# Inverse row sums spread by ScalarE and GpSimd, row maxima taken by pairs of heads, orders laid out anew

## What was changed

Three things are changed. The inverse row sums were spread on VectorE by two 128 x 512 operations, one per half; now VectorE takes the reciprocal in place and scales the 16 numbers of a row, ScalarE writes the spread high half, and GpSimd the low one. The row maxima and their shift, taken for four heads at once, are taken for two heads at a time, and the exponentials of a pair wait only for their own pair's shift. The lists of steps of all five queues are reordered, with the new steps in them (here cut to a few lines).

```diff
 BATCH_PE = """
-    scores:0.0.0 project_v:0.0 values:-1.3.1 values:-1.3.2 project_v:0.1 scores:0.0.1 project_v:0.2 out:-1.0
-    out:-1.1 project_qk:0.1.0 out:-1.2 scores:0.0.2 project_qk:0.1.1 project_v:0.3 gate:0.0 out:-1.3 values:0.0.0
-    scores:0.1.0 gate:0.1 values:0.0.1 up:0.0 gate:0.2 values:0.0.2 up:0.1 scores:0.1.1 up:0.2 gate:0.3
-    project_qk:0.2.0 up:0.3 project_qk:0.2.1 gate:0.4 scores:0.1.2 project_qk:0.3.0 up:0.4 gate:0.5 scores:0.2.0
...
+    scores:0.0.0 values:-1.3.2 project_v:0.1 scores:0.0.1 project_v:0.2 project_v:0.3 out:-1.0 project_qk:0.1.0
+    out:-1.1 scores:0.0.2 project_qk:0.1.1 out:-1.2 values:0.0.0 out:-1.3 values:0.0.1 gate:0.0 up:0.0 scores:0.1.0
+    project_qk:0.2.0 values:0.0.2 gate:0.1 up:0.1 scores:0.1.1 gate:0.2 up:0.2 project_qk:0.2.1 gate:0.3 up:0.3
+    values:0.1.0 scores:0.1.2 project_qk:0.3.0 gate:0.4 up:0.4 project_qk:0.3.1 scores:0.2.0 gate:0.5 values:0.1.1
...
 BATCH_ACT = """
-    exp:0.0.0.0 exp:0.0.0.1 v_hi:0.0 a_hi:-1.3 p_hi:0.0.0.0 v_hi:0.1 p_hi:0.0.0.1 v_hi:0.2 exp:0.0.1.0 p_hi:0.0.1.0
-    exp:0.0.1.1 p_hi:0.0.1.1 qk_hi:0.1.0 exp:0.0.2.0 p_hi:0.0.2.0 exp:0.0.2.1 v_hi:0.3 p_hi:0.0.2.1 tanh:0.0
-    qk_hi:0.1.1 tanh:0.1 exp:0.1.0.0 p_hi:0.1.0.0 h_hi:0.0 exp:0.1.0.1 tanh:0.2 p_hi:0.1.0.1 h_hi:0.1 a_hi:0.0
...
+    exp:0.0.0.0 v_hi:0.0 exp:0.0.0.1 a_hi:-1.3 p_hi:0.0.0.0 v_hi:0.1 p_hi:0.0.0.1 v_hi:0.2 exp:0.0.1.0 exp:0.0.1.1
+    v_hi:0.3 p_hi:0.0.1.0 p_hi:0.0.1.1 qk_hi:0.1.0 exp:0.0.2.0 p_hi:0.0.2.0 exp:0.0.2.1 p_hi:0.0.2.1 inverse_hi:0.0
+    qk_hi:0.1.1 tanh:0.0 h_hi:0.0 exp:0.1.0.0 exp:0.1.0.1 tanh:0.1 p_hi:0.1.0.0 p_hi:0.1.0.1 h_hi:0.1 a_hi:0.0
+    qk_hi:0.2.0 tanh:0.2 exp:0.1.1.0 p_hi:0.1.1.0 h_hi:0.2 exp:0.1.1.1 tanh:0.3 p_hi:0.1.1.1 qk_hi:0.2.1 h_hi:0.3
...
 BATCH_POOL = """
-    qk_lo:0.1.1 join:0.0 h_lo:0.0 h_lo:0.1 a_lo:0.0 rope_sin:0.2.0 rope_add:0.2.0 h_lo:0.2 rope_sin:0.2.1
-    rope_add:0.2.1 qk_lo:0.2.0 qk_lo:0.2.1 h_lo:0.3 rope_sin:0.3.0 rope_add:0.3.0 h_lo:0.4 qk_lo:0.3.0
...
+    inverse_lo:0.0 qk_lo:0.1.1 join:0.0 h_lo:0.0 rope_sin:0.2.0 rope_add:0.2.0 h_lo:0.1 a_lo:0.0 qk_lo:0.2.0
+    h_lo:0.2 rope_sin:0.2.1 rope_add:0.2.1 qk_lo:0.2.1 h_lo:0.3 rope_sin:0.3.0 rope_add:0.3.0 h_lo:0.4
...
@@ -371,6 +378,10 @@
+        def over_heads(numbers):
+
+            return numbers[:, :, :].rearrange("p t (h o) -> p (t h) o", o=1).broadcast_to([P, TILES * GH, HD])
@@ -719,27 +730,24 @@
                 nc.vector.scalar_tensor_tensor(v[:, LO, t, :], v_bank(t), QKV_OUT, v[:, HI, t, :], ALU.mult,
                                                ALU.subtract).then_inc(v_lo, 1)
 
-            def maxima(a, r):
-                n = 3 * a + r
-                dve.wait_ge(scored, n + 1)
+            def maxima(a, r, pair):
+                n = 6 * a + 2 * r + pair
+                heads = slice(2 * pair, 2 * pair + 2)
+                dve.wait_ge(scored, 3 * a + r + 1)
                 for i, at in ROUNDS[r]:
-                    last = nc.vector.tensor_reduce(top[:, SLOT[i], :], ps_s[:, :, at:at + (i + 1) * P], AX.X, ALU.max)
+                    last = nc.vector.tensor_reduce(top[:, SLOT[i], heads], ps_s[:, heads, at:at + (i + 1) * P], AX.X, ALU.max)
                 last.then_inc(max_done, 1)
                 dve.wait_ge(max_done, n + 1)
-                nc.vector.tensor_scalar(shift_p[:, SLOTS[r], :], top[:, SLOTS[r], :], -SCORE,
+                nc.vector.tensor_scalar(shift_p[:, SLOTS[r], heads], top[:, SLOTS[r], heads], -SCORE,
                                         float(np.log(P_SCALE)), ALU.mult, ALU.add).then_inc(shift_done, 1)
 
             def inverses(a):
                 dve.wait_ge(exp_done, 6 * a + 6)
-                nc.vector.reciprocal(inverse[:, :, :], sums[:, :, :]).then_inc(inv_done, 1)
-
-                dve.wait_ge(p_turned[LO], 16 * (3 * a + 2))
-                dve.wait_ge(inv_done, a + 1)
-                spread = inverse[:, :, :].rearrange("p t (h o) -> p (t h) o", o=1).broadcast_to([P, TILES * GH, HD])
-                nc.vector.tensor_scalar(inverse_s[HI], spread, I_SCALE, None, ALU.mult).then_inc(inv_hi, 1)
-                dve.wait_ge(inv_hi, a + 1)
-                nc.vector.scalar_tensor_tensor(inverse_s[LO], spread, I_SCALE, inverse_s[HI], ALU.mult,
-                                               ALU.subtract).then_inc(inv_lo, 1)
+
+                dve.wait_ge(inv_lo, a)
+                nc.vector.reciprocal(sums[:, :, :], sums[:, :, :]).then_inc(inv_raw, 1)
+                dve.wait_ge(inv_raw, a + 1)
+                nc.vector.tensor_scalar(inverse[:, :, :], sums[:, :, :], I_SCALE, None, ALU.mult).then_inc(inv_done, 1)
 
             def split_p(a, r, pair):
                 n = 3 * a + r
@@ -854,7 +862,7 @@
 
             def exp(a, r, pair):
                 n = 3 * a + r
-                act.wait_ge(shift_done, n + 1)
+                act.wait_ge(shift_done, 2 * n + pair + 1)
 
                 if r == 0:
 
@@ -872,8 +880,17 @@
                 n = 3 * a + r
                 act.wait_ge(exp_done, 2 * n + pair + 1)
                 act.wait_ge(p_turned[HI], 16 * n)
+                if r == 0 and pair == 0:
+
+                    act.wait_ge(p_lo, 2 * n)
                 heads = slice(2 * pair, 2 * pair + 2)
                 nc.scalar.activation(p_half(HI, r)[:, heads, :], probs[:, heads, 0:WIDTH[r]], ACT.Copy).then_inc(p_hi, 1)
+
+            def inverse_hi(a):
+                act.wait_ge(inv_done, a + 1)
+
+                act.wait_ge(p_turned[LO], 16 * (3 * a + 2))
+                nc.scalar.activation(inverse_s[HI], over_heads(inverse), ACT.Copy).then_inc(inv_hi, 1)
 
             def split_a(a):
                 act.wait_ge(normed, a + 1)
@@ -953,6 +972,10 @@
                 pool.wait_ge(qk_hi, 2 * a + which + 1)
                 nc.gpsimd.tensor_tensor(qkT[:, a % 2, which, LO, :], x_cos[:, which, :], qkT[:, a % 2, which, HI, :],
                                         ALU.subtract).then_inc(qk_lo, 1)
+
+            def inverse_lo(a):
+                pool.wait_ge(inv_hi, a + 1)
+                nc.gpsimd.tensor_tensor(inverse_s[LO], over_heads(inverse), inverse_s[HI], ALU.subtract).then_inc(inv_lo, 1)
 
             def join(a):
                 pool.wait_ge(p_turned[LO], 16 * (3 * a + 3))
```

More of the change, by code:

```diff
@@ L73 @@
     load_x:1.0 load_x:1.1 turn_p:0.0.0.0 turn_p:0.0.0.1 turn_p:0.0.1.0 turn_p:0.0.1.1 turn_p:0.0.2.0 turn_p:0.0.2.1
[L74 to L77, removed]
+    turn_p:0.1.0.0 turn_p:0.1.0.1 load_x:1.2 load_row turn_p:0.1.1.0 turn_p:0.1.1.1 turn_p:0.1.2.0 turn_p:0.1.2.1
+    turn_p:0.2.0.0 turn_p:0.2.0.1 turn_p:0.2.1.0 turn_p:0.2.1.1 turn_p:0.2.2.0 turn_p:0.2.2.1 load_x:1.3
+    load_res:0.0 turn_p:0.3.0.0 turn_p:0.3.0.1 load_x:2.0 load_x:2.1 load_res:0.1 turn_p:0.3.1.0 turn_p:0.3.1.1
+    load_res:0.2 turn_p:0.3.2.0 turn_p:0.3.2.1
 """
 BATCH_SP = """
[L80 to L84, removed]
+    load_res:-1.3 turn_p:0.0.0.0 turn_p:0.0.0.1 store:-1.0 turn_p:0.0.1.0 turn_p:0.0.1.1 store:-1.1 store:-1.2
+    turn_p:0.0.2.0 store:-1.3 turn_p:0.0.2.1 turn_p:0.1.0.0 turn_p:0.1.0.1 turn_p:0.1.1.0 turn_p:0.1.1.1
+    turn_p:0.1.2.0 turn_p:0.1.2.1 load_x:1.2 turn_p:0.2.0.0 turn_p:0.2.0.1 turn_p:0.2.1.0 turn_p:0.2.1.1 load_x:1.3
+    turn_p:0.2.2.0 turn_p:0.2.2.1 load_res:0.0 turn_p:0.3.0.0 load_x:2.0 turn_p:0.3.0.1 load_res:0.1 load_x:2.1
+    load_res:0.2 turn_p:0.3.1.0 turn_p:0.3.1.1 turn_p:0.3.2.0 turn_p:0.3.2.1
 """
@@ L87 @@
     turn_x:0.0 turn_x:0.1 turn_x:0.2 turn_x:0.3 project_qk:0.0.0 w_check:g0 project_qk:0.0.1 w_check:g1
[L88 to L96, removed]
+    project_v:0.0 w_check:g2 project_v:0.1 scores:0.0.0 project_v:0.2 w_check:g3 w_check:d5 w_check:g4 project_v:0.3
@@ new lines @@
+    project_qk:0.1.0 w_check:g5 w_check:g6 scores:0.0.1 project_qk:0.1.1 w_check:g7 w_check:g8 values:0.0.0
+    w_check:g9 project_qk:0.2.0 w_check:g10 scores:0.0.2 project_qk:0.2.1 w_check:d0 w_check:d1 project_qk:0.3.0
+    values:0.0.1 w_check:d2 scores:0.1.0 w_check:d3 project_qk:0.3.1 w_check:d4 turn_flag known gate:0.0 up:0.0
+    values:0.0.2 scores:0.1.1 turn_x:1.0 gate:0.1 up:0.1 values:0.1.0 gate:0.2 up:0.2 gate:0.3 up:0.3 scores:0.1.2
+    gate:0.4 up:0.4 values:0.1.1 scores:0.2.0 gate:0.5 up:0.5 gate:0.6 values:0.1.2 up:0.6 scores:0.2.1 gate:0.7
@@ L97 @@
+    up:0.7 gate:0.8 up:0.8 values:0.2.0 scores:0.2.2 gate:0.9 up:0.9 gate:0.10 up:0.10 values:0.2.1 scores:0.3.0
+    turn_x:1.1 down0:0.0 down1:0.0 scores:0.3.1 values:0.2.2 turn_x:1.2 down0:0.1 turn_x:1.3 down1:0.1 values:0.3.0
+    project_qk:1.0.0 down0:0.2 project_qk:1.0.1 scores:0.3.2 down1:0.2 project_v:1.0 values:0.3.1 down0:0.3
+    down1:0.3
 """
 BATCH_PE = """
-    scores:0.0.0 project_v:0.0 values:-1.3.1 values:-1.3.2 project_v:0.1 scores:0.0.1 project_v:0.2 out:-1.0
-    out:-1.1 project_qk:0.1.0 out:-1.2 scores:0.0.2 project_qk:0.1.1 project_v:0.3 gate:0.0 out:-1.3 values:0.0.0
@@ L101 @@
-    scores:0.1.0 gate:0.1 values:0.0.1 up:0.0 gate:0.2 values:0.0.2 up:0.1 scores:0.1.1 up:0.2 gate:0.3
```

(50 more changed lines are left out.)

59 lines of the change are left out of this document (33 added, 26 removed).

## The computation

```python
xn = layernorm(x)                       # (x - mean) / sqrt(var + 1e-5), last axis
# attention: 16 heads of 32
q, k, v = split(xn @ Wqkv.T, 3)         # to heads
q = q * cos + rotate_half(q) * sin      # k the same
scores = einsum('bhqd,bhkd->bhqk', q, k) / sqrt(32) + causal_mask
out = einsum('bhqk,bhkd->bhqd', softmax(scores), v)
attn = out @ WO.T
# feed-forward, inner width 1408, ternary weights with scales
g = (xn @ gate_w.T) * gate_s
u = (xn @ up_w.T) * up_s
ffn = ((silu(g) * u) @ down_w.T) * down_s
return x + attn + ffn
```

## The kernel as it stood

| | before |
|---|---|
| median of 3 runs | 1155.55 us (1151.12 to 1157.05) |
| profiled execution | 1156.77 us, span 1155.0 us |
| TensorE busy | 1031.7 us (89%) |
| VectorE busy | 877.6 us (76%) |
| ScalarE busy | 673.8 us (58%) |
| GpSimd busy | 548.5 us (47%) |

### One profiled run, no edit

How to read it: one execution, slowest core, us unless ns; L and a number is a source line. 1 busy time by engine, 2 the same in 40 slices (tenths; PEclk the granted TensorE clock), 3 DMA queues, 4 the chain that set the end, 5 groups by cost and what they waited for, 6 DMA issues and landing times.

```text
span 1155.0 us, 24915 instructions
## 1 busy us (share of the span) xinstructions
PE 1031.7 (89%) x9797; PEld 491.4 (43%) x9797; DVE 877.6 (76%) x1137; ACT 673.8 (58%) x1612; POOL 548.5 (47%) x451
## 2 busy tenths in 40 slices
...
GB/s 362 176 82 94 89 141 91 112 81 112 138 119 97 79 123 140 104 102 83 138 91 123 89 106 133 96 110 97 98 150 117 93 94 102 119 107 104 87 129 87
DMA packets 384854, 132.73 MB, mean 115 GB/s; under 512 B 368864, under 2 KB 368864, under 8 KB 384736
## 3 DMA queue, kind: packets, MB, share of 16 engines
...
## 4 chain that ended last, share of the span: by engine, by line
PE 50%; DVE 17%; DMA 10%; issue 9%; POOL 7%; ACT 3%; SPq 2%; DVEq 0%; POOLq 0%; ACTq 0%
PE ps_f L588 10%; PE ps_a L475 8%; DMA pT<-p_lo_s 7%; PE ps_f L605 7%; PE ps_f L562 6%; DVE p_lo_s L749 6%; PE ps_f L574 5%; DVE top L726 4%; PE ps_v L492 3%; PE ps_s L508 3%; POOL hT L973 3%; PE ps_a L492 3%; SPq L426 2%; PE ps_s L513 2%; PE ps_v L530 2%
## 5 line engine op out<-in xcount | busy, mean ns | idle before, releaser
L866 ACT ACTIVATE probs<-ps_s,shift_p 128x384 f32<-128x384 f32 (+3 forms) x512 | 262.6, 525 | 159.5 <-DVE shift_p L729 135.4
L749 DVE TENSOR_TENSOR p_lo_s<-probs,p_hi_s 128x1024 f16<-128x1024 f32 (+1 forms) x192 | 246.2, 1291 | 45.7 <-DMA pT<-p_lo_s 38.9
L726 DVE TENSOR_REDUCE top<-ps_s 128x4 f32<-128x2048 f32 (+3 forms) x128 | 187.2, 1484 | 20.8 <-PE ps_s L513 20.2
L973 POOL TENSOR_TENSOR hT<-inner,hT 128x512 f16<-128x512 f32 x88 | 118.0, 1341 | 175.2 <-ACT hT L896 174.5
L944 POOL TENSOR_TENSOR x_sin<-x_sin,rope_s 128x512 f32<-128x512 f32 x64 | 105.3, 1646 | 199.3 <-DVE x_sin L715 199.3
L562 PE MATMUL ps_f<-xT,w_all 128*128 128x512 f16 x704 | 175.2, 394 | 23.5 <-DVE inner L760 20.1
L475 PE MATMUL ps_a<-xT,w_all 128*128 128x512 f16 x768 | 184.1, 391 | 5.2 <-DVE x_sin L715 3.8
L574 PE MATMUL ps_f<-xT,w_all 128*128 128x512 f16 x704 | 166.8, 380 | 17.7 <-DVE inner L766 17.6
L876 ACT ACTIVATE p_hi_s<-probs 128x1024 f16<-128x1024 f32 (+1 forms) x192 | 172.2, 916 | 8.8 <-DMA pT<-p_hi_s 7.2
L588 PE MATMUL ps_f<-w_all,hT 128*128 128x512 f16 x640 | 152.9, 392 | 1.1 <-POOL hT L973 1.1
L475 PEld LDWEIGHTS ps_a<-xT,w_all 128*128 128x128 f16 x768 | 76.0, 100 | 98.3 <-issue 10.8
...
## 6 DMA issues: line engine op xcount, KB each, us to landing
...
pT<-p_hi_s SPq DMA_TRANSPOSE x96, 4.3
pT<-p_lo_s SPq DMA_TRANSPOSE x96, 4.3
...
```

The costliest lines, as they stand in the source:

```text
L726: last = nc.vector.tensor_reduce(top[:, SLOT[i], :], ps_s[:, :, at:at + (i + 1) * P], AX.X, ALU.max)
L749: nc.vector.tensor_tensor(p_half(LO, r)[:, heads, :], probs[:, heads, 0:WIDTH[r]], p_half(HI, r)[:, heads, :], ALU.subtract).then_inc(p_lo, 1)
L866: last = nc.scalar.activation(probs[:, h, cols], ps_s[:, h, cols], ACT.Exp, bias=shift_p[:, SLOT[i], h:h + 1], scale=SCORE, accum_out=sums ...
L973: nc.gpsimd.tensor_tensor(hT[:, :, LO, c, :], inner[:, c % 2, :].rearrange("p (t q) -> p t q", t=TILES), hT[:, :, HI, c, :], ALU.subtract) ...
```

## Measured

New time over old: 0.9888, so faster.

| | before | after |
|---|---|---|
| median of 4 runs each | 1156.3 us (1151.12 to 1159.01) | 1143.07 us (1139.04 to 1146.36) |
| ratio, 95% interval | | 0.9888 (0.9856 to 0.992) |
| profiled execution | 1156.77 us, span 1155.0 us | 1139.04 us, span 1137.3 us |
| TensorE busy | 1031.7 us | 1022.3 us |
| VectorE busy | 877.6 us | 907.5 us |

The kernel is 1.1% faster, although three engines other than TensorE are busier, VectorE by 29.9 us. The profiled execution of after is the quickest of its four, at a mean granted clock of 0.976 where the other three had 0.966 to 0.968, so the traces differ by 17.7 us where the medians differ by 13.2.

A forecast was written before the change was run, and what follows sets the result against it. TensorE was taken to bound the kernel, busy 1031.7 of 1155.0 us. Less lateness of VectorE and ScalarE, against added hand-overs, was put at 12 us off its idle time, giving 1143 us, range 1126 to 1157.

The forecast's parts named there:

- What bounds the kernel: TensorE, busy 1031.7 of 1155.0 us; the change can act only on some 120 us idle, where VectorE or ScalarE is late.
- Most of the scores' 13.3 us goes, as the first pair's exponentials begin sooner: TensorE's wait before the scores: exponentials may begin about 1.1 us sooner in a full round, removing most of 13.3 us.
- VectorE left with 19 us less: VectorE's work: 66.8 us of spreads leave, scalings, split maxima and extra shifts return; about 19 us less, 2% of 877.6.
- The price of the split reductions: Row maxima on VectorE: two halves cost 0.144 us more for each of 128 reductions, 18.4 us in all.
- the shifts: On VectorE, three more shifts a group at 0.232 us each, 22.3 us in all.
- the scaling of 16 numbers: On VectorE, a small new step of about 0.24 us by the nearest short row, 7.4 us in all.
- VectorE sooner at the gate and up products, as it has less to do: TensorE's waits for VectorE before these products: VectorE gets there a little earlier; no separate size given.
- ScalarE and GpSimd can take it: Spreads add 20 us to ScalarE and 43 us to GpSimd, which are 58% and 47% busy and have room.
- The strongest way to slower: Inverses pass VectorE, ScalarE and GpSimd before the last transposition; 0.5 us late per group costs 16 us, giving 1171 us.
- The sum of 12 us off TensorE's idle time: Net gain expected from less lateness at TensorE, against some added hand-overs: 12 us.

## Review

### Why the prediction was right in its number and wrong in a part of its sum

The main cause of the gain: the new orders take away TensorE's wait ahead of the up products (17.6 us before, none after) and most of that ahead of the scores (13.3 to 3.7), and the two new operations lower the waits that the same orders bring elsewhere. With the operations of before in the new orders TensorE waited 39.1 us ahead of the gate products and 36.8 for the transposed low halves, and the kernel took 1225.4 us; with both operations these waits are 16.6 and 30.2 us, and it takes 1143.1. The early start of a first pair's exponentials, ahead of the second pair's maxima, keeps ScalarE's in-order queue moving: with it alone taken away (both pairs' exponentials waiting for both shifts from the second batch on, all instructions and orders kept) the kernel took 1232.1 us, ScalarE's wait for the shift rose from 106.3 to 309.1 us, and TensorE's wait ahead of the gate products from 16.6 to 45.2. With the spreads put back on VectorE it took 1182.6 us, and TensorE's wait for the low halves was 43.2 us instead of 30.2. No part gains alone against the 1156 us of before: the orders with the old operations took 1225.4 us, the maxima by pairs in the old orders 1174.1, the moved spreads in the old orders 1164.3, both operations in the old orders 1179.9.

- **The time.** 1143 us was forecast, faster, and 1143.07 was measured. That it comes so close is luck, as several terms behind it are wrong.
- **What bounds the kernel.** The prediction said that only TensorE's idle time could be won, in front of the scores and of the gate and up products. There it was won: the scores' wait fell from 13.3 to 3.7 us and those of the gate and up products together from 37.7 (20.1 and 17.6) to 16.6. But all of TensorE's idle time fell by only 8.3 us in the profiled executions (123.3 to 115.0), and 9.4 us came from its busy time (1031.7 to 1022.3), which the prediction left as it was: the mean granted clock was 0.976 instead of 0.963. The other three executions of the new kernel had 0.966 to 0.968, so how the 13.2 us between the medians divide into idle and busy time stays open.
- **Most of the scores' 13.3 us goes, as the first pair's exponentials begin sooner: right in the effect, wrong in the reason.** The new orders do it. With the maxima for four heads at once in the new orders the wait is 4.5 us; with the maxima by pairs alone in the old orders it is 13.9.
- **VectorE left with 19 us less: wrong.** It has 29.9 us more. The price of the split reductions was right, 18.2 us against 18.4 (208.2 less 190.0, each the sum of four sizes). Mis-sized were the shifts, 54 us more (83.2 less 29.1) against 22, and the scaling of 16 numbers, 16.6 against 7.4. Both were priced by the row of 0.232 us, as instructions that run at once, though the shifts of 128 x 8 took 0.446 us in the same trace of before; they are held up while GpSimd works (last section). The subtractions that form the low half of the probabilities also took 15.8 us more (262.0 less 246.2), a term that the prediction didn't have. Added one by one, VectorE's instructions took 38.7 us more (928.1 to 966.8); the busy time counts overlapping ones once.
- **VectorE sooner at the gate and up products, as it has less to do: right in the effect, wrong in the reason.** VectorE has more to do in the new kernel. Work off VectorE can shorten these waits, but that alone doesn't make the kernel faster: with the spreads alone moved, in the old orders, VectorE was busy 834.7 us, 42.9 less than before, and TensorE waited 26.4 us there instead of 37.7; yet the values and the scores waited longer for the halves from other engines (19.6 us instead of 9.9, and 8.1 us that weren't there), and the kernel was slower by 0.6%. With the maxima for four heads at once in the new orders VectorE was busy 867.5 us, 40 less than in the new kernel, TensorE waited 35.1 us ahead of the gate products, and the kernel took 24 us more.
- **ScalarE and GpSimd can take it.** By their busy time that held: ScalarE's spreads cost 20.1 us for a forecast 20, GpSimd's 38.6 for 43. Left out were the waits that the spreads bring to the head of both queues, 26.2 us on ScalarE and 46.5 on GpSimd.
- **The strongest way to slower.** It was to be the longer path of the inverses through three engines, 16 us. TensorE's wait for transposed low halves did grow from 9.9 to 30.2 us, and the tail by 7.3, but the other waits gave back more, and in the new orders this path is not what made it grow. Told apart by the round (48, 48 and 24 products of values in a group's three rounds), 11.5 of the 20.3 us arose in round 1 (1.4 to 12.9), whose transposition doesn't carry the inverses (11.6 with the spreads put back on VectorE); the 4.96 us in the tail are among them. Round 2, which carries them, went from 8.5 to 17.3 us, but it waited 31.6 with the spreads back on VectorE in the same orders. In the old orders the path does cost something: with the spreads alone moved, round 2 waited 19.6 us.
- **The sum of 12 us off TensorE's idle time** was a judgement of lateness. It is close to the 13.2 us of the medians, but in the profiled executions idle time gave 8.3 us. The forecast took the new orders as something that lets the operations' gain through. The runs show that they are a part of it: the same two operations are worth 82 us in the new orders (1225.4 to 1143.1) and cost 2% in the old.

Open: the old orders were tried with the new steps at two sets of places only, so that some other insertion into them would gain can't be ruled out. Which of the five lists matters most stays open too, as the runs change no list alone but GpSimd's.
